# Four moves in the order of work of a transformer kernel: combination, fourth half-step, squares and root

**Profile.** How to read it: one execution, slowest core, us unless ns; L and a number is a source line. 1 busy time by engine, 2 the same in 40 slices (tenths; PEclk the granted TensorE clock), 3 DMA queues, 4 the chain that set the end, 5 groups by cost and what they waited for, 6 DMA issues and landing times.

```text
span 3505.7 us, 66162 instructions
## 1 busy us (share of the span) xinstructions
PE 2666.0 (76%) x20406; PEld 2137.4 (61%) x20406; DVE 2345.1 (67%) x8164; ACT 1999.8 (57%) x7080; POOL 1853.5 (53%) x1662
## 2 busy tenths in 40 slices
PE   5228888888788877888788877887788877888573
PEld 2216666776567755766567655766566665776462
DVE  6776677666676667666676667766766767766343
ACT  3127777666566665666566665666556665666221
POOL 0026776445655565555655575555655565555413
PEclk9559999999999988999999988999899998999665
DMA  9212224553255523553265523553156523552474
GB/s 370 90 44 78 79 75 146 175 174 113 81 196 196 186 73 131 179 178 115 74 209 198 180 75 133 186 169 114 69 192 208 191 69 114 183 174 97 140 253 129
DMA packets 287021, 511.54 MB, mean 146 GB/s; under 512 B 39968, under 2 KB 159296, under 8 KB 286144
## 3 DMA queue, kind: packets, MB, share of 16 engines
q1 hardware_dynamic: 270288, 473.72, 39.1%
q0 software_dynamic: 16384, 33.59, 2.9%
HBM read 316.58 MB, written 106.69 MB: 121 GB/s over the span
## 4 chain that ended last, share of the span: by engine, by line
PE 44%; DVE 30%; ACT 12%; issue 5%; POOL 3%; DMA 2%; SPq 2%; another core or an unknown queue 1%; DVEq 0%; POOLq 0%; ACTq 0%
PE psum L802 7%; PE psum L852 6%; PE psum L784 6%; ACT arena L1055 5%; DVE arena L1563 5%; DVE arena L1572 4%; DVE arena L1593 4%; PE psum L804 3%; PE psum L759 2%; DVE arena L1591 2%; ACT arena L1063 2%; PE psum L832 2%; PE psum L841 2%; PE psum L902 2%; PE psum L904 2%
## 5 line engine op out<-in xcount | busy, mean ns | idle before, releaser
L1308 POOL TENSOR_TENSOR arena<-arena 128x512 f32<-128x512 f32 (+1 forms) x512 | 745.6, 1478 | 473.9 <-DVE arena L1602 470.7
L1055 ACT ACTIVATE arena<-arena 128x128 f32<-128x128 f32 (+1 forms) x2048 | 901.8, 445 | 21.3 <-DVE arena L1597 21.2
L784 PE MATMUL psum<-arena 128*128 128x128 f32 x3072 | 474.9, 293 | 252.2 <-ACT arena L1063 189.7
L1323 POOL TENSOR_TENSOR arena<-arena 128x512 f32<-128x512 f32 x320 | 401.7, 1282 | 397.8 <-DMA arena<-arena 397.4
L1063 ACT COPY arena<-psum 128x384 f32<-128x384 f32 x1024 | 444.5, 481 | 237.7 <-PE psum L784 221.7
L784 PEld LDWEIGHTS psum<-arena 128*128 128x128 f32 x3072 | 346.3, 146 | 367.2 <-ACT arena L1063 250.6
L802 PE MATMUL psum<-arena 128*64 128x256 f32 x2048 | 374.8, 449 | 131.6 <-DVE xT_lo L1683 129.6
L759 PE MATMUL psum<-arena 64*128 64x128 f32 (+1 forms) x4096 | 423.5, 343 | 22.1 <-DVE arena L1593 8.9
L1593 DVE CUSTOM_DVE_ANT_0 arena<-psum,arena 128x256 f32<-128x256 f32 x1024 | 430.2, 420 | 0.0
L1606 DVE COPY arena<-psum 128x512 f32<-128x512 f32 x256 | 176.5, 689 | 333.3 <-PE psum L804 310.8
L1572 DVE TENSOR_TENSOR arena<-psum,arena 128x512 f32<-128x512 f32 x640 | 390.1, 675 | 1.9 <-PE psum L834 1.8
(11 more groups left out here) (199 smaller groups left out, 5866.7 us busy)
## 6 DMA issues: line engine op xcount, KB each, us to landing
gu<-gu_kept SPq DMA_DIRECT2D x320, 512.0 KB
wd<-wd_kept SPq DMA_DIRECT2D x320, 256.0 KB
arena<-arena SPq DMA_DIRECT2D x128, 384.0 KB, 3.0
arena<-arena SPq DMA_DIRECT2D x128, 256.0 KB
arena<-rows_in SPq DMA_DIRECT2D x320, 64.0 KB
rows_out<-arena SPq DMA_DIRECT2D x320, 64.0 KB
rows_in<-arena SPq DMA_DIRECT2D x34, 512.0 KB, 7.2
rows_out<-arena SPq DMA_DIRECT2D x34, 512.0 KB, 6.5
```

What stands on the lines that cost most here:

```text
L784: mm = T.transpose(psum[:, t_bank(key), j * P:(j + 1) * P], probs[:, q, i, j * P:(j + 1) * P], ident)
L1055: ins = A.activation(a, a, ACT.Exp, bias=negmax[:, q, k:k + 1], accum_out=rowsum[:, q, k:k + 1])
L1308: ins = G.tensor_tensor(a, a, r[:, :, t:t + 1].broadcast_to([P, 4, P * (t + 1)]), ALU.mult)
L1323: G.tensor_tensor(keys_and_queries(it, u), keys_and_queries(it, u), turned_part[:, u, :], ALU.add) \
```

**Old kernel.**

| | before |
|---|---|
| median of 3 runs | 3506.65 us |
| the profiled execution's own time | 3507.49 us |
| its span | 3505.7 us |
| granted TensorE clock, mean of the span | 0.895 |
| PE busy | 2666.0 us, 76% |
| DVE busy | 2345.1 us, 67% |
| ACT busy | 1999.8 us, 57% |
| POOL busy | 1853.5 us, 53% |
| L1606, copy of an attention output, DVE | 689 ns each |
| L1055, exponentials, ACT | 445 ns each, and 190 ns each to read the sum |
| L1689, first of the gate's two operations, DVE | 685 ns each |

**Reference program.**

```python
h = _attention(_rms(x, ln1_w[l]), ...)        # 16 heads of 64, 4 key heads, causal, rotary
x = clip(x + h, -100, 100)
logits = _rms(x, ln2_w[l]) @ wr[l]            # 8 experts, the best 2 are taken
for e in range(8):                            # their sum, weighted by comb
    out += comb[..., e:e+1] * ((silu(z @ wg[l, e]) * (z @ wu[l, e])) @ wd[l, e])
x = clip(x + out, -100, 100)
```

**Modification.** It reorders work, and adds or removes none. DVE: `place(it, 0)` stands ahead of `combine(it + 1)`. PE, DVE, ACT and the numbering of PSUM slots: `place(it, 3)` stands behind `turn_h` and `scores(it, 2)` (on DVE behind `low_h`, `mask_and_max(it, 2)` and `invert(it, 1)`; on ACT behind `square_routed` and `copy_h`). ACT: `square_rows(it + 1)` stands one place later, ahead of `exps(it, 1)` where it stood ahead of `exps(it, 0)`. POOL: `root(it + 1)` stands behind `scatter(it - 2)`.

```diff
@@ number_slots, and the same on PE @@
         place(it, 2)
         if old:
             s["out", it - 1] = len(s)
-        place(it, 3)
         if coming:
             t["h", it + 1] = len(t)
         if now:
             scores(it, 2)
+        place(it, 3)
         if coming:
             qk(it + 1, range(2))
@@ ACT @@
                 if old:
                     copy_probs(it - 1, 2)
-                if coming:
-                    square_rows(it + 1)
                 if now:
                     exps(it, 0)
                 place(it, 1)
                 place_end(it, 1)
                 if old:
                     copy_probs(it - 1, 3)
+                if coming:
+                    square_rows(it + 1)
                 if now:
                     exps(it, 1)
                     copy_v(it)
@@ ACT @@
                 place(it, 2)
                 place_end(it, 2)
-                place(it, 3)
-                place_end(it, 3)
                 if old:
                     square_routed(it - 1)
                 if coming:
                     copy_h(it + 1)
+                place(it, 3)
+                place_end(it, 3)
                 if old:
                     scale_routed(it - 1)
@@ POOL @@
                 if old:
                     normalise(it - 1, 3)
+                if it >= 2:
+                    scatter(it - 2)
                 if coming:
                     root(it + 1)
-                if it >= 2:
-                    scatter(it - 2)
                 if now:
                     normalise(it, 0)
@@ DVE @@
                 if old:
                     invert(it - 1, 3)
+                place(it, 0)
                 if coming and it + 1 >= B:
                     combine(it + 1)
-                place(it, 0)
                 if old:
                     copy_o(it - 1, 2)
```

**Predicted.** PE, 85% busy in a steady part of 51.4 us per sequence, idles in a few joints. Combination 140 us plus fourth place 20 us made 160 us; discounted by a sixth, this gave 3372 us, range 3305 to 3450.

**After the run.** Faster: a run takes 4.6% less time than it did.

The changed kernel takes 3352.14 us (median of 9 runs, 3330.03 to 3360.72) against 3508.71 us (10 runs) of the kernel before on the same chips: ratio 0.954, 95% interval 0.9518 to 0.9563, or 161 us less. The profiled execution took 3336.16 us (span 3334.4 us, granted clock 0.916), 16 us under the median; the one of before took 3507.49 us.

A forecast was written before the change was run, and what follows sets the result against it.

The forecast's parts named there:

- waits that take over: Discount of a sixth on the summed 160 us for other waits replacing the removed ones, giving 3372 us.
- Sequences without half-steps: At the combination, ACT's 3.5 us of exponentials start earlier, saving nearly all of 3.8 us: 18 x 3.6 us.
- half-speed matmuls: On PE, some of the slow matmuls following the hole at the combination should return to full speed; no size given.
- Sequences with half-steps: At the combination, PE's start moves up 3.7 us, of which about 2.5 us stays: 30 x 2.5 us.
- the copy of group 2's output: Copy of 0.69 us, now behind the combination; the second gate product needs its bank, leaving about 2.5 us saved.
- both engines had to be reordered: The combination holds DVE 3.8 us, delaying PE's weighing of group 2, and ACT's squares wait too; both are reordered.
- The fourth place: ACT squares and copies h ahead of that place's down product instead of after it: 0.6 us in some 38 sequences, 20 us.
- The reason given for the small size: At the fourth place, the gate's two DVE operations (1.4 us) then stand before the rotary work, so 0.6 us is kept.
- The way to the slower side: GpSimd's root behind the scatter waits for late squares, costing 4 us in 48 sequences: 3555 us; slower by over 1%: 0.04.

**Why the forecast held, and which of its terms did not.**

The time forecast was 3372 us and 3352 us was measured; 160 us were summed (and then discounted to 135 for waits that take over), and 161 us came. That the sum fits is luck in part: two of its terms are wrong in opposite directions.

**The main cause of the outcome** is the pair of moves that takes ACT's squares from ahead of its exponentials and GpSimd's root from ahead of its scatter. With these two alone the kernel took 3411 us, 106 of the 161 us (ratio 0.9697). Before, the squares waited 157.2 us for the combination between 1200 and 3000 us, with the exponentials behind them, and PE waited 118.4 us for ACT's copies of probabilities, which stand behind those; with the pair moved the first wait is gone and the second is 60.8 us. Just under 100 us of the gain come from the 18 sequences that have a combination and no half-step in their first half.

How the 106 us divide between ACT's list and GpSimd's is not shown, as the root was not moved by itself. GpSimd's list was held as well: in sequence 1 of a batch its normalisation of group 0 started 13.3 us after the sequence's start, right behind the scatter that stood behind the waiting root, though the reciprocals that it needs were there at 10.8 us; with the pair moved it starts at 11.9 us. For ACT's list speaks that with the squares moved alone sequence 1 was already 3.8 us shorter (46.9 against 50.7 us), while every other kind of sequence with a combination became longer.

**Sequences without half-steps: forecast 18 x 3.6 = 65 us, measured 96 us.** The forecast took the saving to be the 3.8 us that ACT stands. In sequence 1 of a batch (the last without half-steps in its first half, where most of the difference is) the exponentials do start 4.5 us earlier (2.5 instead of 7.0 us after the sequence's start), but the next sequence starts 9.0 us earlier. Two terms are missing. The first is PE's clock. PE has holes in its work while ACT stands and after it, the granted clock falls from 2.4 to 1.2 GHz in these stretches, and projections that follow, on the path, take 0.21 instead of 0.12 us each; the forecast had named half-speed matmuls but gave them no size. With the order of before and only PE's hole filled by 48 idle transposes (3482 us for the kernel, ratio 0.992) that sequence took 45.3 instead of 50.7 us, although ACT waited as before. Of these 5.4 us the clock accounts for 2.6 to 2.9. The rest is the second term: DVE's small operations that mark the chosen experts take over 1 us each when they run beside GpSimd's rotary additions and 0.17 us otherwise, and whether they meet depends on the timing. They met in five of six sequences 1 before, in two with the hole filled, and in two with squares and root moved. The Trainium skill says in "TensorE: Matmul & The Clock Gate", section "Why this matters for your kernels", that idle gaps between bursts of matmuls send the engine back to the half rate; this case's traces agree (0.81 against 0.96 in one sequence).

**Sequences with half-steps: forecast 30 x 2.5 = 75 us, measured 35 us** (combination, squares and root together against before, by the starts in the traces; 3375 us for the kernel). The forecast named the loss, the copy of group 2's output that the gate product needs, and took 2.5 us to be left behind it. The move of the combination alone took PE's wait for `xT_lo` from 92.5 to 10.6 us and gave 43.0 us of wait for that copy in its place; the kernel became 19 us faster. About 0.6 us a sequence is left by this move alone, and 1.2 us with ACT's and GpSimd's lists reordered too.

**That both engines had to be reordered** was said, but not that each of them alone is nearly worthless in these sequences. It fits that the combination held two paths of about the same length there: DVE to PE to the gate, and ACT's list. With squares and root alone moved, the exponentials of group 0 start 3.3 us earlier in sequence 3 of a batch, those of group 1 1.0 us later, and sequences 2 to 6 take 0.3 us longer. The Trainium skill says in "PSUM — Partial Sum Buffer", section "Engine vs sequencer instructions", that the queues of these engines are strictly first in, first out; the traces agree, in one sequence 1 of a batch ACT stood 9.57 us at one square, the last 3.9 of them with its exponentials ready behind it.

**The fourth place: forecast 20 us (0.6 us in some 38 sequences; there are 35), measured 20 to 21 us,** both alone (3492 us) and on top of the rest, with intervals of 8 and 12 us. The size holds, but not evenly: alone it gave 1.6 us in the sequences without a combination and 0.2 us in those with one. The mechanism forecast is there: `h_lo` follows the update of `x` by 1.5 us, with no copy of the down product between. But the move did something else that the forecast does not have. DVE's operations that mark the chosen experts mostly no longer run beside GpSimd's additions: their durations add up to 48 us instead of 85 us over the kernel, and in the sequences without a combination they leave the chain, where they stood for 2.5 us. How the 20 us divide between the two was not measured, so the agreement may be luck. The reason given for the small size, the gate's two operations now in front of the rotary work, was not measured by itself either.

**The way to the slower side did not come about, and it was the wrong way round.** The forecast feared that the root behind the scatter would wait for late squares and hold back GpSimd (3555 us). It does wait, 139.6 us of 1800 us, but it waits at a place where that is cheap. With the squares late and the root left ahead of the scatter the kernel took 3667 us, ratio 1.0443: the scatter's 5 us then run behind the wait instead of beside it, and the path from the squares over scatter, normalisation, gather and second root to PE is 16.5 us long. The root's move is what makes the squares' move a gain.

**Open** is what now bounds the sequences with half-steps. Their chain still runs through the combination and the copy of the output (35.5 us of PE's waits), and putting this copy ahead of the combination was not tried.

**What to carry to other kernels.**

An instruction in an in-order list that waits for another engine's late result delays everything behind it; look for the wait that stands in front of ready work, and move the waiter, together with its consumer on the next engine: here moving both gained 106 us, and the waiter without its consumer lost 156 us. When a wait shrinks in the list, look at the wait that grew: clearing one of two paths of equal length mostly renames the wait. Price a hole in PE's work twice, once for the hole and once for the matmuls that run at the lower clock behind it. And compare the durations of single operations before and after, not only their mean: a new order can move a small operation beside, or away from, one that it has to wait out.

**What the runs showed of the hardware.**

- Work that computes nothing made the kernel faster: 48 transposes of 128x128 in each of 20 sequences, put where PE would idle, brought 28 us (ratio 0.992), and the granted clock of the six sequences 1 of a batch, 0.80 to 0.83 and once 0.89 before, was 0.93 to 1.00.
- Small DVE operations were stretched beside GpSimd's work on SBUF. An addition of 128x16 values (L1633) took 0.17 us in 38 of 64 sequences of the kernel before and over 1 us in the other 26, and each of those 26 ended within 0.04 us of the end of a GpSimd addition of 128x512 values. The clipping of 128x256 values took 0.29 us, and 1.75 us (median) in the kernel in which it ran beside GpSimd's normalisation.
- Of the six sequences 1 of a batch in the kernel before, one took 46.2 us, at a granted clock of 0.89, and the five others 50.0 to 53.7 us at 0.80 to 0.83. The five are also those in which L1633 was stretched, so the clock alone does not explain the 4 to 8 us.
